# Moving a weight product from the Vector engine to GpSimd, and the query projection ahead of the scatter

## The chip, the cores and the metric

The kernel runs on one core of one Trainium2 chip, as one launch. The metric is the time of that launch on the device in microseconds (us). Each kernel is timed in several runs; the median counts. One more execution is recorded by the hardware profiler, and its span is the time from the first to the last instruction that it shows. The core has TensorE (matmul, "PE", with its weight loads as "PEld"), the Vector engine ("DVE"), ScalarE ("ACT"), GpSimd ("POOL") and SyncE ("SP", which issues DMAs). They run side by side, each with its own queue in program order, and wait for each other by semaphores.

## The reference, cut to what matters

```
x = x + gnn(layernorm(x), adj, ...)                 # 3327 x 256, graph attention
x = x + ffn(layernorm(x), ...)                      # product-key experts: the stage changed here

q = (hidden @ Wq.T + bq).reshape(s, H=8, 128)       # queries, per head
q = layernorm(q) * ln_g + ln_b
s0, s1 = l2norm(q0) @ l2norm(keys0).T, l2norm(q1) @ l2norm(keys1).T     # 128 scores each
sc0, ix0 = top_k(s0, 16);  sc1, ix1 = top_k(s1, 16)
cs, ci = all sums sc0 + sc1, ix0 + ix1;  fs, pos = top_k(cs, 16);  fi = ci[pos]
w = softmax(fs)
out = sum over h, k of  gelu(hidden . expert_down[fi]) * w * expert_up[fi]
```

The sums of two indices below 128 are below 255, so only the first 256 experts are ever used. The kernel computes the inner product with all 256 of them, and brings the weights into their places by a product with one-hot rows.

## The kernel before, in words

The graph attention fills the first part of the time (up to about 940 us) and is not touched. The expert stage is the function `experts`. It goes over 26 tiles of 128 tokens in 13 groups of two tiles (256 tokens), written as one instruction stream per engine, with an explicit order inside a "turn" g and counting semaphores between the engines. No scheduler stands between: what is written is the order of each queue.

For one group the work is a pipeline over several turns:

- *Queries* (TensorE L1184, ScalarE L1333, L1341): 8 heads, each a split fp16 product into one of two PSUM banks, and three activations from it (`qh`, `qT`, `qq`). GpSimd makes the low half `ql` (L1577, `prepare`).
- *Statistics* (L1194 to L1206; the fp32 products are L1201): sums over the queries by small matmuls, copied by ScalarE at L1345 and turned into deviations. GpSimd's `prepare` (L1581 to L1595) finishes the factors. *Scores* (L1217): TensorE into two banks, ScalarE copies them to `z`.
- *topk* (Vector engine, L1436): eight pairs of searches over `z` (max, replace, max, index, index).
- *sums* (GpSimd, L1597 to L1614): the 50 candidate sums of a head and their expert numbers. *select* (Vector engine, L1471): the best 16 of the candidates, tile 0 and then tile 1; in front of tile 1 stands the reciprocal of the factors (L1469), which comes after the wait for GpSimd's sums.
- *arguments* (GpSimd, L1618; L1623 and L1624), *weights* (ScalarE, L1374: exponentials, L1376 and L1377), *totals* in three steps (Vector engine, L1499, L1502, L1505), *normalise* (GpSimd, L1630 to L1636).
- *transposes* (TensorE, L1230) and *merges* (L1245) bring weights and expert numbers to rows of slots, `wh` and `eu` (ScalarE, L1390, L1391). *inner* (L1255) with `gelu` (L1403) is the product with the 256 experts.
- *onehots* (Vector engine, L1507): `wl`, the low half of the weights; 8 comparisons for `ob`; the high product `wob[0]` (L1516, 92 partitions by 4096 elements), the low product in place in `ob` (L1517, the same size), and 32 comparisons for `oa` (L1519), whose last raises `oh`.
- *scatter* (TensorE, L1271, L1282): 256 small products of `oa` with both weight products, in four quarters over three banks; the fourth waits for the first scaled product. *products* (Vector engine, L1524, L1530): four scalings by the gelu values. *final* (TensorE, L1288, L1292): 16 fp32 products with `expert_up`, 8 a tile. *results* (ScalarE L1372, GpSimd L1642): the output tiles, stored by SyncE.

The order in a turn g of the middle loop:

- TensorE: queries(g+2), transposes(g), statistics(g+2), merges(g), deviations(g+2), inner(g), scores(g+2), scatter(g), final(g). Transposes also wait for the result copies of the group before (`res`, L1233), whose banks they write.
- ScalarE: the same order with its own parts, and weights(g+1) and results(g) at the end. Before the loop it does weights(0).
- Vector engine: first pair of topk(g+1), totals step 0, products(g-1), totals step 1, second pair, totals step 2, the other six pairs, select(g+1), onehots(g).
- GpSimd: normalise(g), results(g-1), prepare(g+2), sums(g+1), arguments(g+1, 0), wait for `oh`, arguments(g+1, 1).

Of the kernel before, what the change touches and what calls it, by code (L numbers as in the profile page):

```python
# [56 lines left out]
def hold(eng, sem, value):  # L57


    eng.wait_ge(sem, value)  # L60
    eng.nop(nofuse=True)
# [826 lines left out]
GT = G * P  # L888
# [205 lines left out]
def experts(nc, yT, scratch_x1, merge, up, k, out):  # L1094

    with ExitStack() as ctx:
# [52 lines left out]
            "q_mm", "q_out", "stdx", "stdxT", "stdT", "stats", "std", "statsd", "fac", "facd", "qls", "eud", "inverted", "z_mm", "z_out", "z_free", "fstep", "tstep",  # L1149
# [6 lines left out]
        with nc.Block() as block:  # L1156
# [24 lines left out]
            def _(pe):  # L1181
# [89 lines left out]
                def scatter(g):  # L1271
                    pe.wait_ge(S_["oh"], g + 1)
                    for q in range(2 * G):
                        bank = ps_b[q % 3]
                        if q == 3:
                            pe.wait_ge(S_["prod"], 2 * G * g + 2 * G + 1)
                        for m in range(HALF_G):
                            tok = (q // 2) * P + (q % 2) * (P // 2) + m * QUAD
                            for kt in range(KT):
                                for part in range(2):  # L1280
                                    at = kt * GT + tok
                                    last = t_.matmul(bank[:].rearrange("p (b m g) -> p b m g", b=EB, g=QUAD)[:, :, m, :],  # L1282
                                                     oa[:, at // QUAD].rearrange("p a g -> p (a g)"),
                                                     wob[part][:, :, at:at + QUAD],
                                                     start=kt == 0 and part == 0, stop=kt == KT - 1 and part == 1)
                        last.then_inc(S_["sct"], 1)
# [9 lines left out]
                def turn(g, more=True):  # L1296


                    pe.wait_ge(S_["gelu"], QUAD * 4 * g + 2 * QUAD)
                    if more:  # L1300
                        queries(g + 2)
# [7 lines left out]
                    if more:  # L1309
                        scores(g + 2)  # L1310
                    scatter(g)
# [10 lines left out]

                pe.wait_ge(in_up, 16 * QUAD)
                with pe.Fori(0, NGRP - 2) as g:
                    turn(g)
                turn(NGRP - 2, False)
                turn(NGRP - 1, False)

            @block.scalar
            def _(act):  # L1330
# [77 lines left out]
                for g in range(2):  # L1408
                    queries(g)
                    statistics(g)  # L1410
                    deviations(g)
                    scores(g)
                weights(0)
                with act.Fori(0, NGRP - 2) as g:
                    queries(g + 2)
# [5 lines left out]
                    scores(g + 2)  # L1421
                    weights(g + 1)
                    results(g)
                for g in (NGRP - 2, NGRP - 1):
# [8 lines left out]
            def _(dve):  # L1433
# [73 lines left out]
                def onehots(g):  # L1507
                    lk = chain(dve, S_["ostep"], 4 + EB, g)
# [7 lines left out]
                    lk(v.tensor_tensor(wob[0][:], ob[:], wh[:].unsqueeze(1).to_broadcast([KR, EB, KT * GT]), ALU.mult))  # L1516
                    v.tensor_tensor(ob[:], ob[:], wl[:].unsqueeze(1).to_broadcast([KR, EB, KT * GT]), ALU.mult)  # L1517
# [25 lines left out]
                def turn(g, first=False, more=True):  # L1543
# [4 lines left out]
                    if not first:  # L1548
                        products(g - 1)
# [3 lines left out]
                    topk(g + 1, range(2, U // 2))  # L1553
# [15 lines left out]
            def _(pool):  # L1569
# [55 lines left out]

                def normalise(g):
# [17 lines left out]
                def turn(g, first=False, more=True):  # L1644
# [10 lines left out]
                    arguments(g + 1, 1)  # L1655
                g_.nop().then_inc(S_["resd"], G)
# [12 lines left out]
                results(NGRP - 2)  # L1669
                results(NGRP - 1)  # L1670
# [81 lines left out]
```

## Time and profile before

| | us |
|---|---|
| median of 3 runs (lowest, highest) | 1873.79 (1873.43, 1874.46) |
| the profiled execution's own time | 1874.69 |
| its span | 1873.0 |
| busy in the span: PE, PEld, DVE, ACT, POOL | 1322.7, 1061.6, 1566.8, 846.9, 605.2 |

Each engine's busy time is summed over the whole span; the Vector engine is busy for 84% of it. Idle time of an engine that does not set the end costs nothing, so the table alone does not say what an edit is worth. That is read from waits and from the order of time inside one stretch.

### The profile page before, as it was taken

Reading aid. Unit: us, or ns where it says so; the run is one execution under the profiler, and the core shown is the slowest. Engines: PE = TensorE matmul, PEld = TensorE weight load, DVE = VectorE, ACT = ScalarE, POOL = GpSimd, SP = SyncE. Lnnn points to the kernel's source line nnn. Section 1 sums busy time; section 2 is a strip of 40 time slices with the busy share of each in tenths; the row PEclk is TensorE's granted clock in tenths of the full one; section 3 lists DMA queues with packets and bytes.
Section 4 is the critical chain, followed back from the end, with each engine's and each line's share of the span. In section 5 each row is a group of like instructions: output and inputs, shape, how many; then the busy total and the mean of one; then the engine's idle time right before and its main releaser. Section 6 shows DMA issues by size and latency. Waiting matters only on the chain.

```text
span 1873.0 us, 46667 instructions
## 1 busy us (share of the span) xinstructions
PE 1322.7 (71%) x15107; PEld 1061.6 (57%) x15107; DVE 1566.8 (84%) x6355; ACT 846.9 (45%) x1311; POOL 605.2 (32%) x930
## 2 busy tenths in 40 slices
PE   3749999677877778731487796686687669669535
PEld 2547777576767767721243575465456447456434
DVE  5764444699999999958849999999999999999973
ACT  1510000688888888833344343353354244345112
POOL 0222222033232322343015352353354345335320
PEclk9969999899899998975566777796787777778668
DMA  4155554212121211131100000000000000000000
GB/s 116 59 142 99 103 99 89 84 68 74 37 74 37 74 74 38 37 106 39 36 30 2 1 13 12 1 12 12 1 12 12 1 12 12 10 3 12 12 1 18
DMA packets 36359, 78.39 MB, mean 42 GB/s; under 512 B 7530, under 2 KB 26653, under 8 KB 36124
## 3 DMA queue, kind: packets, MB, share of 16 engines
q1 hardware_dynamic: 27688, 53.34, 8.2%
q0 software_dynamic: 3744, 22.14, 6.7%
q10 hardware_dynamic: 4820, 1.85, 0.4%
q14 instruction: 84, 0.69, 0.1%
q8 instruction: 23, 0.38, 0.1%
HBM read 85.29 MB, written 13.95 MB: 53 GB/s over the span
## 4 chain that ended last, share of the span: by engine, by line
DVE 22%; PE 12%; POOL 7%; issue 5%; ACT 4%; DVEq 0%; POOLq 0%; DMA 0%; ACTq 0%
DVE f_oa L1519 4%; PE f_psb L1292 4%; PE f_pss L1201 3%; DVE f_idx L1463 2%; POOL f_ecand L1613 2%; POOL f_cand L1613 2%; PE f_psb L1282 2%; DVE f_zr L1452 2%; DVE f_idx L1458 2%; DVE f_wob L1516 2%; DVE f_ob L1517 2%; DVE f_top L1456 1%; DVE f_top L1448 1%; ACT f_qT L1341 1%; DVE f_ob L1515 1%
## 5 line engine op out<-in xcount | busy, mean ns | idle before, releaser
L590 ACT ACTIVATE g_amask<-yT,g_nv 128x1664 fp8e4<-128x1664 f32 x224 | 363.0, 1676 | 73.9 <-PE g_acc L658 62.9
L658 PE MATMUL g_acc<-xd,g_amask 128*128 128x132 f16 x2912 | 216.1, 228 | 111.5 <-DVE g_amask L638 81.4
L658 PEld LDWEIGHTS g_acc<-xd,g_amask 128*128 128x128 fp8e4 x2912 | 185.8, 100 | 134.4 <-issue 134.1
L625 DVE TENSOR_SCALAR g_dmask<-yT,g_nv 128x1664 fp8e4<-128x1664 f32 x192 | 238.8, 1244 | 0.0
L1282 PE MATMUL f_psb<-f_wob,f_oa 92*128 92x32 f16 x1664 | 92.5, 188 | 187.0 <-DVE f_oa L1519 176.3
L1282 PEld LDWEIGHTS f_psb<-f_wob,f_oa 92*128 92x128 f16 x1664 | 90.0, 104 | 190.8 <-DVE f_oa L1519 178.9
L468 DVE TENSOR_SCALAR a_col<-a_pst 128x1024 uint8<-128x1024 bf16 x104 | 99.1, 1016 | 109.4 <-PE a_pst L497 109.4
L658 PE MATMUL g_acc<-xd,g_dmask 128*128 128x132 f16 x2496 | 186.9, 227 | 4.7 <-DVE g_dmask L641 4.7
L638 DVE SCALAR_TENSOR_TENSOR g_amask<-g_amask,adjT 128x416 uint32<-128x416 uint32 x224 | 151.9, 678 | 22.0 <-ACT g_amask L590 21.8
L658 PEld LDWEIGHTS g_acc<-xd,g_dmask 128*128 128x128 fp8e4 x2496 | 162.3, 100 | 6.9 <-issue 6.9
L504 PE MATMUL a_psd<-xd,a_col 128*128 128x264 f16 x1352 | 160.5, 277 | 0.0
L504 PEld LDWEIGHTS a_psd<-xd,a_col 128*128 128x128 fp8e4 x1352 | 128.5, 96 | 26.0
L673 POOL TENSOR_TENSOR xd<-xd 128x429 f32<-128x429 f32 x16 | 34.8, 2175 | 331.8 <-ACT xd L598 331.8
L641 DVE TENSOR_TENSOR g_dmask<-g_dmask,adjT 128x416 uint32<-128x416 uint32 x192 | 121.8, 634 | 0.0
L1292 PE MATMUL f_psb<-upb,f_hh 128*128 128x256 f32 x416 | 113.6, 440 | 0.0
L481 ACT ACTIVATE a_raw<-a_psd 128x264 f32<-128x264 f32 x52 | 17.5, 388 | 208.3 <-PE a_psd L504 208.3
L1463 DVE FIND_INDEX8 f_idx<-f_top,f_zr 128x8 uint16<-128x128 f32 x416 | 111.2, 287 | 0.0
L1458 DVE FIND_INDEX8 f_idx<-f_top,f_z 128x8 uint16<-128x128 f32 x416 | 111.1, 286 | 0.0
L1452 DVE MATCH_REPLACE8 f_zr<-f_top,f_z 128x128 f32<-128x128 f32 x416 | 110.1, 276 | 0.0
L67 PE MATMUL f_psq<-yT,wqT 128*128 (+1 forms) x624 | 88.1, 284 | 29.8 <-ACT f_qq L1341 26.2
L1292 PEld LDWEIGHTS f_psb<-upb,f_hh 128*128 128x128 f32 x416 | 92.8, 227 | 15.9
L1365 ACT ACTIVATE f_z<-f_psz 128x512 f32<-128x512 f32 x104 | 62.1, 597 | 74.2 <-PE f_psz L1227 74.2
(258 smaller groups left out, 3116.9 us busy)
## 6 DMA issues: line engine op xcount, KB each, us to landing
yT<-in_adj POOLq DMA_DIRECT2D x25, 831.8 KB, 7.2
xd<-scratch_x SPq DMA_DIRECT2D x16, 858.0 KB, 5.8
yT<-scratch_u SPq DMA_DIRECT2D x16, 832.0 KB, 4.4
scratch_x<-p_xb SPq DMA_DIRECT2D x8, 429.0 KB, 2.5
scratch_x<-xd SPq DMA_DIRECT2D x8, 429.0 KB, 2.6
f_x<-scratch_x SPq DMA_DIRECT2D x26, 128.0 KB, 2.1
out<-f_x SPq DMA_DIRECT2D x25, 128.0 KB, 1.7
p_xs<-in_x SPq DMA_DIRECT2D x3, 768.0 KB, 8.4
```

The costliest lines, as they stand in the source:

```text
L468: v.tensor_scalar(col[s][:, g0:g0 + w, :].rearrange("p a b -> p (a b)"), ps_t[n][:, 0:w * P], 0.0, 64.0, ALU.not_equal, ALU.mult).then_inc ...
L504: last = t_.matmul(ps_d[s][k][:, 0:8 * HA], col[s][:, j, :].bitcast(FP8), xd[:, 4 * k:4 * k + 4, j, :], start=j == 0, stop=j == T - 1)
L590: s_.activation(buf[n][:], ub[s], ACT.Sign, bias=nv[s][:, j:j + 1], scale=-1.0, saturate=False).then_inc(signs, 1)
L625: v.tensor_scalar(buf[n][:], ub[s], nv[s][:, j:j + 1], 2.0, ALU.is_gt, ALU.mult, saturate=False).then_inc(made, 1)
L638: v.scalar_tensor_tensor(bits, bits, 1, edges, ALU.logical_shift_right, ALU.bitwise_and).then_inc(ready, 1)
L641: v.tensor_tensor(bits, bits, edges, ALU.bitwise_and).then_inc(ready, 1)
L658: last = t_.matmul(acc[:, b, c * XC:(c + 1) * XC], buf[n][:, it * P:(it + 1) * P], xo[s][:, :, j, :], start=(j == 0 and c == 0), stop=j == ...
L1282: last = t_.matmul(bank[:].rearrange("p (b m g) -> p b m g", b=EB, g=QUAD)[:, :, m, :], oa[:, at // QUAD].rearrange("p a g -> p (a g)"), w ...
L1292: last = t_.matmul(ps_b[1 + t][:, 0:D], hh[:, t, b, :], k.up[:, b, :], start=b == 0, stop=b == EB - 1)
L1452: v.match_replace(zq(u, s, n), hi(u, n), zz(u, s, n), LOW).then_inc(S_["tstep"], 1)
L1458: last = v.max_index(idx[:, u, n, 0:8], hi(u, n), zz(u, s, n))
L1463: last = v.max_index(idx[:, u, n, 8:16], lo(u, n), zq(u, s, n))
```

## The change

Five edits in the expert stage.

1. The low product leaves `onehots`. GpSimd makes it in a new step `low_weights`, which is behind arguments(g+1, 1) in a turn, and behind results(NGRP-2) at the end. A semaphore `ones0` says that the high product has been made (so that `ob` may be overwritten), `wlow` that the low one is there.
2. The scatter waits for `wlow` besides `oh`.
3. Queries of a group are projected half a turn sooner: queries(g+3) between scores(g+2) and scatter(g), instead of queries(g+2) at the head of the turn; on ScalarE queries(g+3) ahead of weights(g+1). queries(2) stands before the loop, on ScalarE ahead of weights(0).
4. The loops of TensorE and ScalarE are one turn shorter, with that turn written out.
5. The scalings of products(g-1) move from behind the first pair of searches to behind the third.

```diff
@@ tensor
                 def scatter(g):
                     pe.wait_ge(S_["oh"], g + 1)
+                    pe.wait_ge(S_["wlow"], g + 1)
...
-                def turn(g, more=True):
-                    pe.wait_ge(S_["gelu"], QUAD * 4 * g + 2 * QUAD)
-                    if more:
-                        queries(g + 2)
+                def turn(g, more=2):
                     transposes(g)
...
                     if more:
                         scores(g + 2)
+                    if more > 1:
+                        pe.wait_ge(S_["gelu"], QUAD * 4 * (g + 1) + 2 * QUAD)
+                        queries(g + 3)
                     scatter(g)
                     final(g)
...
+                queries(2)
                 pe.wait_ge(in_up, 16 * QUAD)
-                with pe.Fori(0, NGRP - 2) as g:
+                with pe.Fori(0, NGRP - 3) as g:
                     turn(g)
-                turn(NGRP - 2, False)
-                turn(NGRP - 1, False)
+                turn(NGRP - 3, 1)
+                turn(NGRP - 2, 0)
+                turn(NGRP - 1, 0)
@@ scalar
+                queries(2)
                 weights(0)
-                with act.Fori(0, NGRP - 2) as g:
-                    queries(g + 2)
+                def turn(g, more=True):
                     transposed(g)
...
                     scores(g + 2)
+                    if more:
+                        queries(g + 3)
                     weights(g + 1)
                     results(g)
+                with act.Fori(0, NGRP - 3) as g:
+                    turn(g)
+                turn(NGRP - 3, False)
@@ vector
-                    lk(v.tensor_tensor(wob[0][:], ob[:], wh[:]..., ALU.mult))
-                    v.tensor_tensor(ob[:], ob[:], wl[:].unsqueeze(1).to_broadcast([KR, EB, KT * GT]), ALU.mult)
+                    v.tensor_tensor(wob[0][:], ob[:], wh[:]..., ALU.mult).then_inc(S_["ones0"], 1)
...
                     topk(g + 1, range(0, 1))
                     totals(g, 0)
-                    if not first:
-                        products(g - 1)
                     totals(g, 1)
                     topk(g + 1, range(1, 2))
                     totals(g, 2)
-                    topk(g + 1, range(2, U // 2))
+                    topk(g + 1, range(2, 3))
+                    if not first:
+                        products(g - 1)
+                    topk(g + 1, range(3, U // 2))
@@ gpsimd
+                def low_weights(g):
+                    hold(pool, S_["ones0"], g + 1)
+                    g_.tensor_tensor(ob[:], ob[:], wl[:].unsqueeze(1).to_broadcast([KR, EB, KT * GT]), ALU.mult).then_inc(S_["wlow"], 1)
...
                     pool.wait_ge(S_["oh"], g + 1)
                     arguments(g + 1, 1)
+                    low_weights(g)
...
                 normalise(NGRP - 1)
                 results(NGRP - 2)
+                low_weights(NGRP - 1)
                 results(NGRP - 1)
```

## Rows read from the trace of the kernel before

**Rows 1.** Waits, 1141.5 to 1746.3 us: total us, times, longest.
```profile
POOL f_be L1623 <- DVE f_oa L1519: 163.8, 9, 18.2
PE f_psb L1282 <- DVE f_oa L1519: 113.6, 9, 13.5
DVE f_fac L1469 <- POOL f_ecand L1613: 10.8, 9, 1.6
```
**Rows 2.** Timeline of a slow turn: start, duration, engine, line; idle before.
```profile
1343.40 0.40 POOL L1623 TENSOR_TENSOR f_be<-f_best 128x128 f32<-128x128 f32 x1 [18.20 <-DVE f_oa L1519]
...
1351.58 9.32 PE L1292 MATMUL f_psb<-upb,f_hh 128*128 128x256 f32 x32
...
1360.94 0.38 ACT L1372 ACTIVATE f_res<-f_psb 128x256 f32<-128x256 f32 x1 [3.07 <-PE f_psb L1292]
...
1369.06 1.04 PE L1238 MATMUL f_psb<-ident,f_wm 128*100 128x128 f32 x8
...
1370.58 4.76 PE L1201 MATMUL f_pss<-rsq,f_qq 128*128 128x3 f32 x32
...
1370.67 2.13 POOL L1577 TENSOR_TENSOR f_ql<-f_qT,f_qh 128x1024 f16<-128x1024 f32 x1 [2.16 <-ACT f_qq L1341]
...
1376.66 0.24 ACT L1345 ACTIVATE f_stt<-f_pss 128x80 f32<-128x80 f32 x1 [4.08 <-PE f_pss L67]
...
1399.18 1.28 ACT L1376 ACT_TABLE_LOAD   x1
...
1411.29 0.40 POOL L1623 TENSOR_TENSOR f_be<-f_best 128x128 f32<-128x128 f32 x1 [18.19 <-DVE f_oa L1519]
```
**Rows 3.** Timeline of the fast turn behind it.
```profile
1419.26 7.92 PE L1292 MATMUL f_psb<-upb,f_hh 128*128 128x256 f32 x32
...
1441.86 0.24 ACT L1345 ACTIVATE f_stt<-f_pss 128x80 f32<-128x80 f32 x1 [3.00 <-PE f_pss L67]
...
1477.29 0.40 POOL L1623 TENSOR_TENSOR f_be<-f_best 128x128 f32<-128x128 f32 x1 [18.20 <-DVE f_oa L1519]
```
**Rows 4.** Groups by line, 1141.5 to 1746.3 us: count, busy us, mean ns, idle before.
```profile
L1530 DVE SCALAR_TENSOR_TENSOR f_hh<-f_psb,acts 128x512 f32<-128x512 f32 x36 | 23.1, 683 | 7.1 <-PE f_psb L1282 7.1
L1517 DVE TENSOR_TENSOR f_ob<-f_ob,f_wl 92x4096 f16<-92x4096 f16 x9 | 20.6, 2289 | 0.9
L1636 POOL TENSOR_TENSOR f_wm<-f_wm,f_cr 128x800 f32<-128x800 f32 x9 | 16.9, 1877 | 1.3
L1631 POOL TENSOR_TENSOR f_cr<-f_cr,f_zsum 128x800 f32<-128x800 f32 x9 | 13.8, 1528 | 0.0
```
**Rows 5.** GpSimd beside the Vector engine in the attention: by line (min/median/max ns), and timeline.
```profile
L673 POOL TENSOR_TENSOR xd<-xd x16: 965/2230/2562, 373.9 to 815.2; 128x429 f32<-128x429 f32 x16
...
L625 DVE TENSOR_SCALAR g_dmask<-yT,g_nv x192: 1069/1074/1868, 346.2 to 810.0; 128x1664 fp8e4<-128x1664 f32 x192
...
610.79 1.78 DVE L625 TENSOR_SCALAR g_dmask<-yT,g_nv 128x1664 fp8e4<-128x1664 f32 x1
```
**Rows 6.** Windows: length, busy (count) of PE, PEld, DVE, ACT, POOL, then PEclk, DMA.
```profile
1343.30:1351.50 8.20, 6.95 (x254) 6.85 (x255) 6.89 (x36) 1.18 (x2) 1.22 (x2) 0.50 0.00 1
...
1419.40:1427.20 7.80, 7.80 (x35) 6.68 (x35) 7.74 (x50) 0.38 (x1) 2.04 (x1) 0.91 0.00 0
```
**Rows 7.** Timeline at the start of the expert stage's first turn.
```profile
1013.75 0.42 ACT L1376 ACTIVATE f_be<-f_be 128x256 f32<-128x256 f32 x1
...
1016.02 0.40 DVE L1499 TENSOR_REDUCE f_zsum<-f_be 128x16 f32<-128x256 f32 x1
...
1021.25 0.15 DVE L1505 TENSOR_SCALAR f_zsum<-f_zsum 128x16 f32<-128x16 f32 x1
...
1023.13 0.54 ACT L1341 ACTIVATE f_qq<-f_psq,bqc 128x256 f32<-128x256 f32 x1
```
**Rows 8.** Timeline of the last two groups, at the end.
```profile
1819.57 2.21 POOL L1630 TENSOR_SCALAR f_wm<-f_cr 128x800 f32<-128x800 f32 x1 [7.01 <-DVE f_zsum L1505]
...
1842.04 6.56 DVE L1519 TENSOR_SCALAR f_oa<-f_ea 92x512 f16<-92x512 uint16 x32
```

More of the change, by code:

```diff
@@ L1148, in experts @@
         S_ = {n: sem("f_" + n) for n in (
-            "q_mm", "q_out", "stdx", "stdxT", "stdT", "stats", "std", "statsd", "fac", "facd", "qls", "eud", "inverted", "z_mm", "z_out", "z_free", "fstep", "tstep",
+            "q_mm", "q_out", "stdx", "stdxT", "stdT", "stats", "std", "statsd", "fac", "facd", "qls", "eud", "ones0", "wlow", "inverted", "z_mm", "z_out", "z_free", "fstep", "tstep",
             "top", "pool", "csum", "esum", "sel", "arg", "expd", "wgtd", "masked", "mstep", "tr", "trout", "mrg", "whd",
@@ L1507, in onehots @@
                 def onehots(g):
-                    lk = chain(dve, S_["ostep"], 4 + EB, g)
+                    lk = chain(dve, S_["ostep"], 3 + EB, g)
                     dve.wait_ge(S_["whd"], g + 1)
@@ L1515, in onehots @@
                         lk(v.tensor_scalar(ob[:, b, :], eb[:], float(b), None, ALU.is_equal), wait=b == EB - 1)
-                    lk(v.tensor_tensor(wob[0][:], ob[:], wh[:].unsqueeze(1).to_broadcast([KR, EB, KT * GT]), ALU.mult))
-                    v.tensor_tensor(ob[:], ob[:], wl[:].unsqueeze(1).to_broadcast([KR, EB, KT * GT]), ALU.mult)
+                    v.tensor_tensor(wob[0][:], ob[:], wh[:].unsqueeze(1).to_broadcast([KR, EB, KT * GT]), ALU.mult).then_inc(S_["ones0"], 1)
                     for a in range(EA):
```

## The prediction

> **What bounds the kernel now.** I read the waits first, over the nine middle turns of the expert stage, then one slow and one fast turn in order of time, then the two ends of the stage. In this stage the Vector engine hardly stops, so any edit that takes work from it looks like a gain. The reader should see two things that qualify this. GpSimd waits 18.2 us and TensorE 12.6 (113.6/9) in each turn for the end of the one-hot rows [rows 1], so there is room on both. But the Vector engine also waits for GpSimd's candidate sums at L1469, 10.8 us in nine waits with 1.6 as the longest [rows 1]: six turns of 1.6 and three of about 0.4. In the six, a second chain is as long as the Vector engine's own work: scatter, final product, query projection, transposes, statistics (TensorE), then deviations and sums (GpSimd), then the selection (Vector engine). From one start of L1623 to the next a slow turn takes 67.89 us [rows 2] and a fast one 66.0 [rows 3]: 67.3 in the mean of six and three.
>
> **The change, part by part.** I count from the start of GpSimd's L1623, just after the one-hots end; the slow turn first [rows 2].
>
> *Vector engine.* One product leaves: 2.29 us [rows 4], with its gap 2.4 a turn.
>
> *Low product on GpSimd.* It is 4096 elements a partition, on two-byte operands, which GpSimd never multiplies in this trace. Nearest is L1636, a product of two full tensors: 1.877 us for 800 elements, 2.35 ns each, so 9.6 us. L1631, with one operand repeated, is the low end: 1.528/800, 7.8 us. The high end is L673 beside a busy Vector engine, 2.23 us for 429 elements [rows 5]: 21 us, but that row holds a wait for the other engine. Half of L1636's rate, 4.8 us, is possible if two-byte data go in pairs. I take 9.4, near L1636.
>
> By the Trainium skill, "GPSIMD Engine Reference", section 3.1, an addition of 2048 fp32 elements takes 4.497 us on this engine; an estimate from it is 9.0 us for 4096, which would change the sum by under 1 us at each end of the stage. No run here shows that size.
>
> *The scatter now waits for it.* L1623 and L1624 come first, about 1.3 us with 0.40 for L1623 [rows 2]; so the low product ends at 1.3 + 9.4 = 10.7, and the scatter starts 10.8 later than now. All 256 scatter products take 7.0 us (6.95 for 254, at a granted clock of 0.50, the lower level of 1.2 GHz [rows 6]), three quarters of them 5.3: at 16.0. The fourth quarter needs the first scaled product on the Vector engine. That now stands behind three pairs of searches: 5.23 us from L1499 to L1505 around one pair [rows 7], so 4.7 a pair, 14.1 for three, 0.8 for the sums' small steps, 0.6 before the turn's first search, 0.7 for the product itself [rows 4]: 16.2. So the later place of the scaling just matches the scatter. The fourth quarter ends at 18.0, and final starts there instead of at 1351.58 - 1343.40 = 8.2.
>
> *The chain to the next selection.* Final takes 9.3 [rows 2], so it ends at 27.3; the result copy (0.38) at 27.7. Transposes wait for that copy, not for queries: 1.5 us more (1369.06 to 1370.58), 29.3; statistics take 6.05 (1370.58 to 1376.63): 35.4. Before, L1345 stood at 1376.66 - 1343.40 = 33.3. So the 8.2 us of queries that leave this chain are more than paid for by a final that ends 9.8 later: 2.1 us later in all. GpSimd's side (0.7 for the output sum, twice 2.13 for L1577 [rows 2]) is ready at 32.7 and hidden behind the first part of the statistics. From L1345 to the next turn's L1623 there are 34.6 us, now 32.2. The turn: 35.4 + 32.2 = 67.6, against 67.9, -0.3.
>
> The fast turn [rows 3]: final 7.92, and 14.7 us from its end to L1345 against 15.8, so statistics of 5.0. 18.0 + 7.9 + 0.4 + 1.6 + 5.0 + 32.2 = 65.1, against 66.0: -0.9. The mean of six and three is -0.5. Final now starts 7.3 us into TensorE's busy stretch and not 8.2, so it has more of the low clock: the clock is at 0.50 in the scatter and 0.91 in a fast final [rows 6]; I add 0.4. That leaves -0.1 a turn, -1 us for ten turns. Without this chain the turn would be 2.4 plus the wait at L1469 shorter; that is where the 24 us go.
>
> *Queries moved in front of the scatter.* TensorE and ScalarE are idle then (TensorE's 12.6 us before the one-hots end). ScalarE is through with the scores 22.5 us after L1345 (the table load at 1399.18 [rows 2]); queries then take 8.8 (below), to 31.3 after it, and the scatter comes at 32.2 + 10.8: the move costs TensorE nothing. On ScalarE the queries now precede the exponentials, which need a table load (1.28, to 32.6) and GpSimd's arguments (32.2 + 1.2 = 33.4): free by 0.8 us. Were a second table load needed for the queries, the exponentials would be 0.5 late, and the pair of searches that stands before the totals would hide that. No DMA is issued or passed by a moved step.
>
> *Start of the stage* [rows 7]. ScalarE now does queries(2) ahead of weights(0). It is done with the scores at 1013.75 - 1.28 = 1012.5; queries take 8.8 (from L1376's end at 1014.17 to 1023.67, less some 0.7 for the second exponential), to 1021.3; then the table load and L1376's 0.42: 1023.0. The Vector engine wants that result at 1016.02, and totals stand ahead of all further searches: it stops 7.0 us, and normalise, transposes and statistics move with it. Less 2.4: +4.6. Nothing hides it: the candidate sums of this turn are late by as much.
>
> *Twelfth turn.* It makes no queries or statistics; it is the Vector engine's: -2.3.
>
> *The end* [rows 8]. Products(11) wait for the scatter, and totals steps 1 and 2 stand behind them, and normalise(12) behind those (it waited 7.01 us for L1505). All of it moves by 10.8. In the last one-hots nothing separates the low product from the 32 comparisons (6.56 us). The trace shows what the two engines do to each other: L673 takes 0.97 us at its fastest and 2.23 at its median; L625 on the Vector engine takes 1.07 in the median, and 1.78 at 610.79, beside GpSimd's products [rows 5]. They take turns. So low product and comparisons add up: 9.4 + 6.5 = 15.9 from the high product's end against 2.4 + 6.6 = 9.0: +7.0. Side by side it would be +0.6.
>
> The Trainium skill says so too ("SBUF — State Buffer", section "Who interferes with whom"): whichever of the two engines issues first holds the shared pair of ports for its whole instruction. The comparisons here fall under it, the searches (one input) do not, and by that rule the sum stays as it is, where side by side it would be 6.4 lower. The rows above bear it out for other instructions.
>
> **Sum.** -1 + 4.6 - 2.3 + 10.8 + 7.0 = +19.1. From the profiled execution's own 1874.69 us (span 1873.0): 1893.8. The median of the runs is 0.9 lower, so I forecast 1893 us.
>
> **Rivals.**
> *A, faster: the low product is short.* At 4.8 us the scatter starts at 6.1; the scaling still sets the fourth quarter at 16.2, but the clock has risen by then, and final (about 7.2) and statistics (5.0) run at the high level: 18.0 + 7.2 + 0.4 + 1.6 + 5.0 + 32.2 = 64.4, -2.8 a turn, -28; ends 4.6 - 2.3 + 6.2 + 2.4. Sum -17: 1857. For: GpSimd's real rate on two-byte data is unknown. Against: its two-tensor rows agree on some 2.1 to 2.35 ns whatever they write (L1577 writes fp16). It decides once a turn is 1.1 us shorter, which pays its ends (10.9 us). 0.25.
> *B, the low product is long.* At 3 ns an element, 12.3 us: the scatter's third quarter ends at 18.9, 2.7 behind the scaling, +27 for ten turns, and 3 at each of two places at the end: 1926. For: no row of this type. Against: L1636. 0.08.
> *C, nothing held at the end.* All as forecast, but the last low product beside the comparisons: 1886. 0.17.
> *D, gain and ends cancel.* The clock stays up through final and statistics, every turn is like the new fast one, 65.1 to 65.3: 67.3 less that is 2.1, -21 against the ends' +20.1: 1873. For: three of nine turns are fast. Against: the scatter still starts after an idle stretch of some 10 us, at the low clock. 0.12.
> That the change does not do what it says is no case of its own: the Vector engine surely loses the product; the question is only who is late next.
>
> **How the numbers follow.** The forecast has 0.38, C 0.17, B 0.08, A 0.25, D 0.12. Within 0.2% of before (3.7 us, about what a measurement tells from nothing) is D, 0.12; faster is A, 0.25; slower the other three, 0.63. The range goes from A's middle to 10 above the forecast, leaving out half of A and B: 1856 to 1903. The likeliest case alone: 1887 to 1901.
>
> **What would show it.** L1623 to L1623 some 67 us with the wait at L1469 (and at the candidates of L1486) grown to 3 us or more: the chain is right. Low product about 9.4 us. The Vector engine idle 7 us before L1499 near 1016. The last L1519 rows stretched or starting late by the low product. Wrong: turns near 64 and hardly a wait for GpSimd; or a wait of more than 1 us at the products for the scatter in each turn, which is B.

## The result, and the profile after

| | us |
|---|---|
| before, beside it on the same chip (5 runs) | 1873.79 (1869.68 to 1877.15) |
| after, median of 5 runs | 1885.94 (1883.18 to 1888.75) |
| ratio after / before, 95% interval | 1.0065 (1.0050 to 1.0080) |
| span of the profiled execution, before and after | 1873.0, 1884.3 |

The change makes the kernel 0.65% slower, 12 us. The forecast was 1893 us: the side is right, the size 7 us too large.

The page of the changed kernel, its busy times and one group (count, busy us, mean ns of one, idle before):

```profile
PE 1310.7 (70%) x15107; PEld 1050.5 (56%) x15107; DVE 1546.8 (82%) x6342; ACT 848.3 (45%) x1311; POOL 708.2 (38%) x943
...
L1638 POOL TENSOR_TENSOR f_ob<-f_ob,f_wl 92x4096 f16<-92x4096 f16 x13 | 103.1, 7929 | 11.4 <-DVE f_wob L1525 11.4
```

The Vector engine has 20 us less work in all and GpSimd 103 us more, 13 low products of 7.93 us each. The kernel is slower all the same. Where the time went is read as before from waits and from the order of time.

Waits of the changed kernel over nine middle turns, 1146.5 to 1745.1 us (total us, times, longest), which answer to [rows 1]; L1632 is the former L1623, L1478 the former L1469, L1495 the former L1486. The first row counts a tenth wait, which touches the edge of the stretch:

```profile
POOL f_be L1632 <- DVE f_oa L1527: 161.6, 10, 16.2
PE f_psb L1283 <- POOL f_ob L1638: 102.1, 9, 11.6
...
DVE f_fac L1478 <- POOL f_ecand L1622: 15.2, 9, 1.7
...
DVE f_best L1495 <- POOL f_cand L1622: 8.1, 8, 1.3
DVE f_hh L1538 <- PE f_psb L1283: 7.1, 9, 0.8
```

TensorE now waits at the scatter for the low product and no more for the one-hots. The Vector engine's wait for GpSimd's sums has grown to 23.3 us in nine turns (15.2 + 8.1), 2.6 a turn.

One turn of the changed kernel in order of time, which answers to [rows 2, 3]:

```profile
1411.98 0.40 POOL L1632 TENSOR_TENSOR f_be<-f_best 128x128 f32<-128x128 f32 x1 [16.17 <-DVE f_oa L1527]
...
1413.16 7.92 POOL L1638 TENSOR_TENSOR f_ob<-f_ob,f_wl 92x4096 f16<-92x4096 f16 x1
...
1421.23 0.18 PE L1283 MATMUL f_psb<-f_wob,f_oa 92*128 92x32 f16 x1 [11.54 <-POOL f_ob L1638]
...
1428.18 0.21 PE L1283 MATMUL f_psb<-f_wob,f_oa 92*128 92x32 f16 x1 [1.67 <-DVE f_hh L1538]
...
1429.91 8.39 PE L1293 MATMUL f_psb<-upb,f_hh 128*128 128x256 f32 x32
...
1440.14 4.62 PE L1201 MATMUL f_pss<-rsq,f_qq 128*128 128x3 f32 x32
...
1446.08 0.24 ACT L1348 ACTIVATE f_stt<-f_pss 128x80 f32<-128x80 f32 x1 [3.74 <-PE f_pss L67]
...
1478.65 0.40 POOL L1632 TENSOR_TENSOR f_be<-f_best 128x128 f32<-128x128 f32 x1 [16.15 <-DVE f_oa L1527]
```

Counted from L1632: the scatter starts at 9.25, its fourth quarter at 16.20 (it waits 1.67 for the first scaling), final at 17.93, the statistics are out at 34.10, the next L1632 comes at 66.67.

The ends. First the start of the stage, the changed kernel (answers to [rows 7]), then its last two groups (answers to [rows 8]):

```profile
1022.85 1.28 ACT L1379 ACT_TABLE_LOAD   x1
1024.15 0.42 ACT L1379 ACTIVATE f_be<-f_be 128x256 f32<-128x256 f32 x1
...
1024.60 0.42 DVE L1508 TENSOR_REDUCE f_zsum<-f_be 128x16 f32<-128x256 f32 x1 [8.31 <-ACT f_be L1379]
```

```profile
1807.67 0.40 POOL L1632 TENSOR_TENSOR f_be<-f_best 128x128 f32<-128x128 f32 x1 [15.44 <-DVE f_oa L1527]
...
1816.91 0.19 PE L1283 MATMUL f_psb<-f_wob,f_oa 92*128 92x32 f16 x1 [33.70 <-POOL f_ob L1638]
...
1845.20 14.28 DVE L1527 TENSOR_SCALAR f_oa<-f_ea 92x512 f16<-92x512 uint16 x32
...
1845.43 8.03 POOL L1638 TENSOR_TENSOR f_ob<-f_ob,f_wl 92x4096 f16<-92x4096 f16 x1 [11.36 <-DVE f_wob L1525]
```

The stage in four parts, cut at the starts of GpSimd's first arguments (L1623 before, L1632 after):

| part | before | after | difference | forecast |
|---|---|---|---|---|
| up to the first cut | 1074.55 | 1080.76 | +6.2 | +4.6 |
| ten middle turns | 671.9 | 664.3 | -7.6 | -1 |
| the twelfth turn | 64.9 | 62.6 | -2.3 | -2.3 |
| from the last cut to the end | 61.7 | 76.6 | +14.9 | +17.8 |
| span | 1873.02 | 1884.26 | +11.2 | +19.1 |

### The profile page after: what moved, and what is told of

It reads as the page before. It is cut to its first block, busy times and chain, and to the rows that moved or that the text cites. A ratio compares the mean times of both kernels' runs of the same rounds, so it can differ in the third digit from the quotient of the medians.

```text
span 1884.3 us, 46674 instructions
## 1 busy us (share of the span) xinstructions
PE 1310.7 (70%) x15107; PEld 1050.5 (56%) x15107; DVE 1546.8 (82%) x6342; ACT 848.3 (45%) x1311; POOL 708.2 (38%) x943
## 4 chain that ended last, share of the span: by engine, by line
DVE 21%; PE 14%; POOL 8%; issue 5%; ACT 2%; POOLq 0%; DVEq 0%; DMA 0%; ACTq 0%
PE f_psb L1293 5%; DVE f_oa L1527 4%; PE f_pss L1201 3%; DVE f_idx L1472 2%; POOL f_ecand L1622 2%; DVE f_zr L1461 2%; POOL f_cand L1622 2%; PE f_psb L1283 2%; DVE f_idx L1467 2%; DVE f_top L1465 2%; DVE f_top L1457 2%; DVE f_wob L1525 1%; PE f_psz L67 1%; DVE f_ob L1524 1%; DVE f_cr L1501 1%
## 5 line engine op out<-in xcount | busy, mean ns | idle before, releaser
L590 ACT ACTIVATE g_amask<-yT,g_nv 128x1664 fp8e4<-128x1664 f32 x224 | 363.3, 1676 | 73.8 <-PE g_acc L658 62.6
L1375 ACT ACTIVATE f_res<-f_psb 128x256 f32<-128x256 f32 x26 | 10.0, 383 | 307.4 <-PE f_psb L1293 307.4
L1461 DVE MATCH_REPLACE8 f_zr<-f_top,f_z 128x128 f32<-128x128 f32 x416 | 110.5, 280 | 0.0
L1638 POOL TENSOR_TENSOR f_ob<-f_ob,f_wl 92x4096 f16<-92x4096 f16 x13 | 103.1, 7929 | 11.4 <-DVE f_wob L1525 11.4
```

Of the source, the lines that this page charges most:

```text
L590: s_.activation(buf[n][:], ub[s], ACT.Sign, bias=nv[s][:, j:j + 1], scale=-1.0, saturate=False).then_inc(signs, 1)
L1461: v.match_replace(zq(u, s, n), hi(u, n), zz(u, s, n), LOW).then_inc(S_["tstep"], 1)
```

## The experiments

Every kernel below is the changed kernel with the edit shown; the time is the median, and the ratio is against the kernel before, run beside it on the same chip (its median there was 1873.05, 1874.32 and 1876.58 us in the three sets). The table has means over the middle turns (ten of each kernel, nine of the kernel before), in us after the start of GpSimd's first arguments, read from the timelines. "Final + statistics" is the time of these two steps together, "statistics out" the start of ScalarE's copy of them. "Sums" is the Vector engine's wait for GpSimd's sums per turn (at L1478 and L1495).

| kernel | final starts | final + statistics | statistics out | sums | turn |
|---|---|---|---|---|---|
| before, slow / fast | 8.1 / 8.0 | 15.4 / 13.0 | 33.2 / 30.7 | 1.4 | 67.8 / 66.0 |
| after | 17.7 | 14.3 | 33.8 | 2.6 | 66.4 |
| queries only, seven turns / three | 8.0 | 16.8 / 13.8 | 32.2 / 29.5 | 1.0 | 66.7 |
| queries only, unused products before the transposes | 8.0 | 14.6 | 29.0 | 0.4 | 66.1 |
| both ends mended | 17.7 | 14.3 | 33.9 | 2.6 | 66.5 |
| that, unused products before the scatter | 17.7 | 14.4 | 33.9 | 2.6 | 66.5 |
| that (without them), scalings behind the second pair | 16.1 | 14.1 | 32.0 | 0.4 | 67.2 |
| low product shared by halves | 13.1 | 14.4 | 29.3 | 0.3 | 65.2 |
| low product on GpSimd in quarters | 13.0 | 14.1 | 29.0 | 0.4 | 64.1 |

### The end: the low product of the last two groups back on the Vector engine

```diff
-                    low_weights(g)
+                    if more:
+                        low_weights(g)
...
-                low_weights(NGRP - 1)
+# in onehots, for the last two groups:
+                    if low:
+                        v.tensor_tensor(ob[:], ob[:], wl[:]..., ALU.mult).then_inc(S_["wlow"], 1)
```

> The changed kernel, but the last two groups' low product is made by the Vector engine again, as before the change. Theory 1 (the end of the stage pays for the change in two places: the scatter of group 11 waits 9.3 us for GpSimd, and the last comparisons are stretched from 6.56 to 14.29 us): 9.3 - 2.4 = 6.9 and 5.3 us come back, about 12 us less than the changed kernel, near 1874. Rival (these waits are hidden: normalise(12) would be late anyway, for the exponentials or the result copies): under 4 us less, 1882 or more.

Measured: 1874.55 us (1870.46 to 1876.72), ratio 1.0006 (0.9993 to 1.0019): 11.4 us less than the changed kernel. The last one-hots of this kernel, Vector engine:

```profile
1836.74 2.29 DVE L1528 TENSOR_TENSOR f_ob<-f_ob,f_wl 92x4096 f16<-92x4096 f16 x1
1838.95 6.57 DVE L1530 TENSOR_SCALAR f_oa<-f_ea 92x512 f16<-92x512 uint16 x32
```

The same 32 comparisons take 6.57 us here, and 14.28 beside GpSimd's 8.03 in the changed kernel, where the sum of the two is 14.6. The trace of the changed kernel shows how. Its first two comparisons, and then the third and fourth:

```profile
1845.20 0.51 DVE L1527 TENSOR_SCALAR f_oa<-f_ea 92x512 f16<-92x512 uint16 x2
...
1845.61 8.22 DVE L1527 TENSOR_SCALAR f_oa<-f_ea 92x512 f16<-92x512 uint16 x2
```

GpSimd's product starts at 1845.43. The third comparison, at 1845.61, lasts 8.02 us, as long as the product; the others take 0.3. One comparison was held for the whole product, so the two engines took turns. That is shown: nothing else differs between the two kernels at this place.

### The start: the exponentials ahead of the queries

```diff
                 # scalar, before the loop
-                queries(2)
                 weights(0)
+                queries(2)
```

> The changed kernel, but ScalarE makes weights(0) ahead of queries(2) before its loop. Theory 1 (the Vector engine stands for 8.3 us before L1508 in the first turn only because of that order): the wait goes, all later turns move up by it, 8 us less than the changed kernel, near 1878. Rival (the first turn is set by statistics and sums of GpSimd, which then are the next to be late since queries(2) comes later again): 0 to 3 us less, with the time back in a wait at L1478 of the first turn.

Measured: 1879.42 us (1876.85 to 1882.43), ratio 1.0037 (1.0023 to 1.0052), 6.5 less than the changed kernel. ScalarE of this kernel at that place, then its Vector engine:

```profile
1011.81 0.42 ACT L1379 ACTIVATE f_be<-f_be 128x256 f32<-128x256 f32 x1
```

```profile
1014.13 0.39 DVE L1508 TENSOR_REDUCE f_zsum<-f_be 128x16 f32<-128x256 f32 x1
```

L1508 does not wait any more. The last copy of scores stands at 1009.90 here and at 1012.02 in the changed kernel, so 2.1 us of the difference at the first cut (1070.32 against 1080.76) come from ahead of the stage; the other 8.3 are the wait. The traces have the 8 us that were expected at the first cut. The medians give 6.5; the stretch from the last cut to the end is 1.5 us longer in this trace, and in the kernels with the end mended that stretch varies from 61.3 to 64.7 us.

### Only the queries moved

The Vector engine makes all low products again, and the scalings stand behind the first pair; the queries stay where the change put them.

```diff
+                    v.tensor_tensor(ob[:], ob[:], wl[:]..., ALU.mult).then_inc(S_["wlow"], 1)   # in onehots
...
                     totals(g, 0)
+                    if not first:
+                        products(g - 1)
                     totals(g, 1)
...
-                    low_weights(g)                       # GpSimd
```

> Only the move of the queries: the low product is on the Vector engine again in every turn and the scalings stand behind the first pair of searches. Theory 1 (the moved queries take 8 us out of the second chain, so the Vector engine is alone the bound; the low product on GpSimd puts more back): no wait at L1478's place beyond 0.4 us, a turn of 65.7 us in every turn against 67.2 before and 66.4 changed; with the start's 8 us: 1867. Rival (the queries were hidden, the gain in the middle turns comes from the product taken off the Vector engine): a turn of 67.2, 1882.

Measured: 1878.96 us (1874.21 to 1882.37), ratio 1.0030 (1.0019 to 1.0042). A miss: 12 us more than expected. Seven of ten turns have statistics of 8.25 us instead of 5.1 to 5.3. TensorE of this kernel in such a turn, its transposes; then its windows (length, PE busy, granted clock, DMA):

```profile
1368.73 1.94 PE L1238 MATMUL f_psb<-ident,f_wm 128*100 128x128 f32 x8 [4.09 <-POOL f_wm L1652]
```

```profile
1354.90:1364.60 9.70, 9.70 (x47) 0.74 0.00 1
1364.70:1368.70 4.00, 0.00 (x0) 0.76 0.00 0
1368.70:1371.30 2.60, 2.57 (x16) 0.50 0.29 101
1371.30:1379.50 8.20, 8.20 (x84) 0.50 0.12 33
```

With the queries gone from between final and the transposes, TensorE stands idle there for 4.1 us, waiting for GpSimd's normalise. After it the granted clock is 0.50, the lower level of 1.2 GHz, for the transposes and all the statistics. In the turns of [rows 2, 3] the same statistics had 0.70 and 0.95. So the old place of the queries had a use that the forecast and this expectation did not see. The idle stretch is there in all ten turns and the transposes stand at 0.50 in each of those read; what differs is how long the low level lasts (the three turns with short statistics have 0.82 or 0.83 in them). The length of the idle stretch does not tell the turns apart: it is 4.9 to 5.1 us in those three, and both shorter and longer in the other seven (4.1 to 5.6). Whether the low clock made the miss is tested further down.

### Only the low product moved

The queries are back at the head of the turn on both engines, and so is the start of the stage; GpSimd makes the low product.

```diff
+                    pe.wait_ge(S_["gelu"], QUAD * 4 * g + 2 * QUAD)
+                    if more:
+                        queries(g + 2)
                     transposes(g)
...
-                        queries(g + 3)
                     scatter(g)
```

> Only the move of the low product (and of the scalings behind the third pair of searches): queries stand at the head of the turn again, on both engines. Theory 1 (GpSimd's 7.9 us and the later scaling lengthen the chain scatter, final, queries, transposes, statistics, sums one for one): a turn of about 66.4 + 7.9 = 74.3 us with waits of 8 us or more for GpSimd's sums, 1956 in all. Rival (the Vector engine is the bound and the product's 2.4 us come off each turn): a turn of 65, 1865.

Measured: 1961.88 us (1957.77 to 1966.01), ratio 1.0472 (1.0450 to 1.0494). Eight turns of 74.7 to 75.5 us and two of 73.8, near the 74.3 expected. Waits of this kernel over eight turns:

```profile
DVE f_best L1492 <- POOL f_cand L1619: 74.9, 8, 9.8
...
DVE f_fac L1475 <- POOL f_ecand L1619: 13.7, 8, 1.7
```

11.1 us a turn of the Vector engine are now waits for the second chain. That settles what the queries were moved for: in the changed kernel they pay for the later scatter.

### Both ends mended

Both edits of the first two experiments together:

```diff
-                low_weights(NGRP - 1)          # and in the turn before it; both products in onehots
...
-                queries(2)                     # scalar
                 weights(0)
+                queries(2)
```

> Both ends undone together: the last two groups' low product on the Vector engine, and weights(0) ahead of queries(2). Theory 1 (the two ends are separate costs that add up, and the middle turns gain 0.8 us each): 11.4 + 6.5 = 18 us less than the changed kernel, 1868, faster than before by some 5 us. Rival (the ends hide each other, or the middle's gain is bound to them): no faster than before, 1873 or more.

Measured: 1866.89 us (1862.97 to 1869.35), ratio 0.9960 (0.9947 to 0.9973). The change without its two ends is faster than the kernel before by 7 us. By the traces the ten middle turns are 7.1 us shorter; the part up to the first cut is 2.5 shorter, and the part after the last cut 2.1 longer.

### Unused products ahead of the scatter

48 fp16 products whose result nothing reads, on TensorE between the queries and the scatter; with both ends mended.

```diff
                         queries(g + 3)
+                        for _ in range(48):
+                            t_.matmul(ps_b[2][:, 0:512], k.ident16[:], k.wq[0][:, 0, 0:512], start=True, stop=True)
                     scatter(g)
```

> As e5_ends, with 48 products without use (128x512, fp16) on TensorE between the queries and the scatter, where it otherwise idles for 11.5 us. Theory 1 (a part of the chain is the low clock that the idle stretch leaves behind): scatter, final and statistics at the high clock, final 7.2 to 7.9 us instead of 8.1 to 9.5, the turn 1 to 1.5 us shorter, 1855. Rival (the clock in final is not what counts, or the products delay the scatter): a turn of 66.4 to 67, 1868 to 1875.

Measured: 1863.81 us (1861.64 to 1866.21), ratio 0.9952 (0.9935 to 0.9969). A miss: 3 us less than without them, 12 expected. Even the 3 are not clear of noise (the intervals of the two ratios overlap), and the turn is the same, 66.5 us. Windows (length, PE busy, granted clock, DMA) of the changed kernel: three quarters of the scatter, the fourth, the first 4 us of final, the statistics in three pieces. In the second fence those of this kernel: the unused products with the last queries, the same stretches, the statistics in one piece.

```profile
1421.20:1426.50 5.30, 5.27 (x192) 0.50 0.00 2
1428.20:1430.00 1.80, 1.80 (x65) 0.50 0.00 0
1430.00:1432.00 2.00, 2.00 (x8) 0.50 0.00 0
1432.00:1434.00 2.00, 2.00 (x9) 0.90 0.00 0
...
1440.20:1442.00 1.80, 1.80 (x19) 1.00 0.38 134
1442.00:1444.00 2.00, 2.00 (x15) 0.67 0.31 80
1444.00:1446.00 2.00, 2.00 (x53) 0.50 0.00 0
```

```profile
1334.50:1343.80 9.30, 8.14 (x38) 1.00 0.00 1
1343.80:1349.10 5.30, 4.96 (x192) 1.00 0.00 2
1350.50:1352.30 1.80, 1.65 (x63) 0.72 0.00 0
1352.30:1354.30 2.00, 2.00 (x13) 0.50 0.00 0
1354.30:1356.30 2.00, 2.00 (x10) 0.90 0.00 0
...
1362.50:1368.50 6.00, 6.00 (x84) 0.70 0.21 67
```

The unused products do keep the clock at 1.00, the level of 2.4 GHz, through three quarters of the scatter, in seven of nine turns. The scatter gains only 0.3 us by it (4.96 against 5.27 us for 192 products). Then, in the fourth quarter, the clock falls to 0.50 and comes back 2 us into final (in other turns 4), just as in the changed kernel. Final and statistics together stay at 14.4 us. What the scatter leads into is a low stretch in both, so the 10 us of idle time before the scatter are not what causes it. Two other things stand there: the wait in front of the fourth quarter (1.4 to 2.0 us, for the first scaling), and the scatter's small products themselves. In the two other turns the clock falls before that wait, with TensorE busy throughout; three pieces of the scatter in one of them:

```profile
1278.35:1279.35 1.00, 1.00 (x47) 1.00 0.00 0
1279.35:1280.35 1.00, 1.00 (x45) 0.64 0.00 0
1280.35:1281.35 1.00, 1.00 (x44) 0.50 0.00 0
```

So the wait is not needed for the fall. That the small products are the cause is not shown: 1.2 us of idle time still stand before the scatter in most turns, and no kernel here has other products in their place.

### Only the queries, with the idle stretch before the transposes filled

The "queries only" kernel with the start mended and 18 unused products between final and the transposes.

```diff
                 def turn(g, more=2):
+                    if more > 1:
+                        for _ in range(18):
+                            t_.matmul(ps_b[0][:, 0:512], k.ident16[:], k.wq[0][:, 0, 0:512], start=True, stop=True)
                     transposes(g)
```

> As e3_queries_only (low product on the Vector engine), with weights(0) ahead of queries(2), and 18 products without use on TensorE between final and transposes, where it waits 4 us for normalise. Theory 1 (in e3_queries_only the moved queries took away what kept TensorE's clock up, and the statistics took 8.2 us instead of 5 to 6): statistics of 5 to 6 us, the Vector engine alone the bound, a turn of 65.7, 1861. Rival (GpSimd's own steps hold the sums, whatever the clock): a turn of 66.8 as there, 1872.

Measured: 1865.04 us (1860.94 to 1866.25), ratio 0.9950 (0.9933 to 0.9967). Windows of this kernel, the first the unused products, then transposes and statistics:

```profile
1356.00:1360.00 4.00, 3.73 (x18) 1.47 (x15) 4.00 (x28) 0.26 (x1) 3.86 (x4) 1.00 0.00 0
1360.00:1361.40 1.40, 1.28 (x15) 1.29 (x16) 1.40 (x13) 0.00 (x0) 1.40 (x3) 1.00 0.00 0
1361.40:1367.00 5.60, 5.58 (x86) 5.49 (x84) 5.60 (x38) 2.00 (x3) 4.13 (x2) 0.79 0.29 94
```

The clock is 0.79 in the statistics, and they take 5.6 us in nine of ten turns; in the one where it failed they took 8.25 again and the turn 67.2. The turn is 66.1, 0.5 less than without the unused products (of the 14 us between the two kernels, 8 are the start). No other step of the middle turn was edited, so the long statistics of "queries only" were the low clock behind the idle stretch: that is shown. They are about half of what the turn was above the expected 65.7; the other half, 0.4 us, is not explained.

This kernel has the low product on the Vector engine and its turn is 0.4 us shorter than with both ends mended, where GpSimd makes it; their totals, 1865.04 and 1866.89 us, are not clear of each other. The middle turns of the changed kernel thus owe most of their gain to the moved queries: "queries only" has 5.4 of its 7.6 us over ten turns, and moved in one piece the product gives nothing more once the idle stretch is filled.

### The low product shared by halves

With both ends mended: of the 8 blocks the Vector engine makes 4 and GpSimd 4, and the scalings stand behind the second pair.

```diff
+                    v.tensor_tensor(ob[:, 0:4, :], ob[:, 0:4, :], wl[:]..., ALU.mult)            # in onehots
...
-                    g_.tensor_tensor(ob[:], ob[:], wl[:]..., ALU.mult).then_inc(S_["wlow"], 1)
+                    g_.tensor_tensor(ob[:, 4:EB, :], ob[:, 4:EB, :], wl[:]..., ALU.mult).then_inc(S_["wlow"], 1)
```

> As e5_ends, with the low product of the middle turns split: the Vector engine makes 4 of the 8 blocks (1.2 us), GpSimd the other 4 (4.0 us), and the scalings stand behind the second pair of searches. Theory 1 (the chain from the low product through final and statistics to the sums sets the turn, and it is final's start that counts, at 17.9 us now and at 14 then): the chain gets 3.9 us shorter, the Vector engine 1.2 longer, which makes it the bound: a turn of 64.6 us, no wait at L1478's place beyond 0.5; 1850. Rival (something else holds GpSimd's sums, such as normalise): turns of 66 or more, 1868 or slower.

Measured: 1851.95 us (1851.27 to 1858.10), ratio 0.9894 (0.9875 to 0.9913). Waits of this kernel over nine turns:

```profile
DVE f_fac L1478 <- POOL f_ecand L1627: 3.1, 9, 0.3
```

The wait for the sums is 0.3 us a turn (0.3 or 0.4 stands in every kernel here whose chain is hidden). The Vector engine sets the turn. It is 65.2 us, 0.6 longer than expected; the total came out 2 us above the expected 1850.

### The scalings a pair earlier, and the low product in quarters

Two kernels, both with both ends mended and the scalings behind the second pair. The first has nothing else. In the second GpSimd makes the whole low product in four pieces of 64 tokens, and each quarter of the scatter waits for its own:

```diff
-                    g_.tensor_tensor(ob[:], ob[:], wl[:]..., ALU.mult).then_inc(S_["wlow"], 1)
+                    for q in range(2 * G):
+                        part = ob[:].rearrange("p b (k n) -> p b k n", k=KT)[:, :, :, q * (P // 2):(q + 1) * (P // 2)]
+                        low = wl[:].rearrange("p (k n) -> p k n", k=KT)[:, :, q * (P // 2):(q + 1) * (P // 2)]
+                        g_.tensor_tensor(part, part, low..., ALU.mult).then_inc(S_["wlow"], 1)
...
                     for q in range(2 * G):
+                        pe.wait_ge(S_["wlow"], 2 * G * g + q + 1)
```

> The kernel with both ends mended and the whole low product on GpSimd in one piece, with one thing changed: the scalings stand behind the second pair of searches, not the third. The scatter still starts 9.2 us after GpSimd's arguments begin, its quarters end at 11.0, 12.8, 14.5 and 16.3. Theory: the Vector engine reaches the scalings at 10.8 and waits 3.4 us in them for TensorE, not 0.8; final starts at 16.2, 1.5 earlier; the wait for GpSimd's sums (2.6 us a turn at L1478 and L1495) goes to nothing. The turn stays at 66.4 us, Vector-bound: 1867 us, the same as with both ends mended. The wait only changes its place. Rival (the chain alone sets the turn): the turn is 1.5 shorter, 64.9, and the total 1852.

Measured: 1876.54 us (1871.47 to 1880.27), ratio 0.9997 (0.9981 to 1.0012). Waits of this kernel over nine turns:

```profile
DVE f_hh L1541 <- PE f_psb L1283: 31.6, 36, 1.0
...
DVE f_fac L1478 <- POOL f_ecand L1624: 3.8, 9, 0.4
```

A miss: 10 us more than expected. Final starts 1.6 us sooner, and the turn is 0.8 us longer (67.2). The rival (the chain alone sets the turn) is out. The wait changed its place as expected: 2.2 less at the sums (2.6 to 0.4), 2.7 more in the scalings (0.8 to 3.5). I had booked both at one size; that they differ by 0.5 is most of the 0.8. The twelfth turn is 68.9 us, 3.9 longer than with both ends mended: it too waits for the scatter in its scalings, 4.4 us. By its waits the kernel has a third chain: low product and scatter, then the scalings, then the rest of the Vector engine's turn.

> The kernel with both ends mended, with GpSimd making the whole low product of the middle turns in four pieces, one for each quarter of the scatter, each raising the semaphore that its quarter waits for, and the scalings behind the second pair of searches. Theory (the chain through scatter, final product and statistics was late only because the scatter waited for the end of all 8 us): a piece takes about 2.0 us, so the scatter starts 3.4 us after GpSimd's arguments begin, not 9.2; its fourth quarter then waits for the first scaling as in the split kernel, final starts at 13.0 to 13.3 and the statistics end at 29.4. The Vector engine has no part of the low product (1.2 us less a turn than in the split kernel) and hardly waits at L1478: turn 64.0, total 1852 - 12 = 1840 us. Rival 1 (a GpSimd instruction has a large fixed cost, or four short rows cost more than one long): pieces of 3 us or more, scatter quarters 3 us apart, final at 15 or later, wait for GpSimd's sums back, turn 65 or more, 1850 or more. Rival 2 (the turn of the split kernel is set by the chain): no change, 65.2 and 1852.

Measured: 1841.94 us (1837.18 to 1845.99), ratio 0.9824 (0.9802 to 0.9846), the fastest kernel of this study. The low product of this kernel (min/median/max ns), then waits over nine turns:

```profile
L1643 POOL TENSOR_TENSOR f_ob<-f_ob,f_wl x44: 2104/2118/2141, 1068.4 to 1716.1; 92x1024 f16<-92x1024 f16 x44
```

```profile
DVE f_fac L1478 <- POOL f_ecand L1624: 3.6, 9, 0.4
```

A piece takes 2.12 us, four of them 8.36, so cutting costs 0.4 us in all. The scatter starts 3.4 us after the arguments, not 9.2, and still the Vector engine has no part of the product. The turn is 64.1 us, Vector-bound. Against the kernel just before it, which differs in the quarters alone, that is 35 us less.

## Why the prediction was right, and where its sizes were off

**The bound.** Right. The second chain takes what the Vector engine gives up. Over nine turns (before 604.8 us, after 598.5) the Vector engine's busy time fell by 19.3 us and its idle time rose by 12.9, most of it the wait for the sums, which grew by 10.9 (12.4 to 23.3). A kernel whose chain is shorter (halves, quarters) gets the time, and one that has the low product on GpSimd without the moved queries loses 8 us a turn. The sign that I had named was a wait of 3 us or more; it is 2.6.

**The low product at 9.4 us.** Mis-sized by 1.5: it takes 7.92, 1.93 ns an element. It sits near the low end of the bounds, L1631 and its repeated operand [rows 4], not near L1636. In a middle turn the error did no harm, since the forecast had the fourth quarter wait for the scaling at 16.2, and it starts at 16.20. By the Trainium skill, "GPSIMD Engine Reference", section 3.1, the estimate from its fp32 addition was 9.0 us; the trace's 7.92 for two-byte operands is 12% under it.

**The middle turns, -1 us.** Measured -7.6, the largest error. The forecast turn was 67.2 (67.6 twice and 65.1 once, and 0.4), measured are 66.4. By steps: final starts at 17.7, not 18.0; from its end to the statistics 1.8, not 2.0; from there to the next turn 32.6, not 32.2; and final with the statistics 14.3, not 14.9. The last is the term that was mis-sized, by 0.6; the other three come to 0.1 together. I had taken over both kinds of turn of before, 15.35 us in the slow one and 12.9 in the fast, two to one, and put 0.4 on top for the clock. But the two kinds of turn have gone. Nine of ten turns have 14.3 to 14.7 (one 13.2): where final has 4 us of the lower level and takes 9.4, the statistics have less of it and take 5.2; where final has 2 us of it and takes 8.4, they take 5.9. Three other kernels of the table have 14.3 or 14.4 in the mean, and the two with 14.1 have it in eight of ten turns and 13 in two. Where the stretch before the transposes is filled with unused products, single turns go from 13.8 to 15.2. With the low product alone on GpSimd, where the queries stand between final and transposes again, it is 15.4 in eight turns and 13.7 or 13.8 in two, much as before. So it was the move of the queries that changed this sum, and not the low product; what fixes it is not settled.

**The start, +4.6.** Measured +6.2: the wait is 8.31 us, not 7.0. The queries end at 1022.8, not at 1021.3. TensorE and ScalarE needed 9.4 us for them, not 8.8, and began 0.9 later. With the exponentials first the wait is gone: shown.

**The twelfth turn, -2.3.** Measured -2.3.

**The end, +17.8.** Measured +14.9, and both terms follow the size of the low product. The scatter of group 11 starts 9.2 us late, forecast 10.8. In the last one-hots the engines take turns as forecast: from the end of the high product to the last comparison 14.2 us, against 8.9 before, +5.3, forecast +7.0. With 7.9 in place of 9.4 in both, the forecast would have been 17.8 - 3.0 = 14.8. The Trainium skill, "SBUF — State Buffer", section "Who interferes with whom", says that an operation which needs the shared pair of ports fully blocks while the other engine holds it, and the one comparison of 8.02 us agrees. The Trainium skill excepts there operations with at most one input in SBUF that are outside the modes with two ports; the comparisons have one input too, but are of a kind that it lists for those modes. The searches do not suffer: L1461 takes 276 ns in the mean beside the low product (1413.2 to 1421.0 us), and its counterpart L1452 276 in the middle turns before.

**The rivals.** A (a low product of 4.8 us) and B (12.3 us) are out by the size of the product. C (no holding at the end) is out: 6.57 against 14.28 us. It names nearly the time that was measured, 1886, but by a term that the trace refutes. D (every turn like the new fast one) has its first half: all turns are nearly alike, but at 66.4, not 65.2. What A and D share is a clock that has risen by the time of final and statistics (the two together in some 13 us, in every turn). With the moved queries that came in two of ten turns at most: an earlier scatter gives it in two (quarters) or none (halves), and a busy TensorE before the scatter in none.

## What to carry to other kernels

Before work is moved off the busiest engine, look for its shortest waits: where they turn up in most of the turns, a second chain is as long, and only what shortens both is worth its price. When a product must move to a slower engine, cut it along the reader's own order and let each part of the reader wait for its part; with both ends mended and the scalings a pair earlier, that raised the worth of this change from 7 us to 35. Test each part of a change by itself: here the queries alone gave most of what the middle turns gained. Price the first and the last turns by themselves: what was done there cost this change 19 us.

## What the runs showed of the hardware

- GpSimd multiplies 92 x 4096 fp16 by an operand repeated over 8 blocks in 7.92 us (7.91 to 8.03 in 13), and 92 x 1024 of it in 2.12 us.
- 32 comparisons of the Vector engine (92 x 512, two-byte) take 6.6 us alone and 14.3 us beside a GpSimd product of 8.0. One of them takes 8.02 us then, the others 0.3.
- TensorE kept busy up to about 1 us before the scatter had a granted clock of 1.00 in three quarters of it (seven of nine turns), and 0.50 in the first 2 us of final all the same. In the two other turns the clock fell from 1.00 to 0.50 while TensorE was busy with scatter products throughout. An idle stretch of 4.1 us in front of the transposes was followed by 0.50 for 10.8 us (the shape of seven turns in ten), and filling it with 18 unused products gave 1.00 and 0.79 instead.
- At the low clock the three quarters of the scatter took 5.27 us, at the full clock 4.96: these 192 products of 32 columns gained 6% from twice the clock.
